# Pieces stored once, a flag from the shift rows, biases folded in column groups, and two steps of the tail on VectorE

### What does this kernel compute?

```python
x = x + 0.5 * ffn(layernorm(x))          # x: 2048 x 128
x = x + attn(layernorm(x))
x = x + 0.5 * ffn(layernorm(x))

def attn(x):                             # 16 heads of 8, pages of 32 rows
    q = x @ wq; lat = x @ w_down; k = lat @ wk_up; v = lat @ wv_up
    q, k = rope(q), rope(k)
    scores = q k^T / sqrt(8), allowed where page(key) <= page(query)
    return softmax(scores) v @ wo

def ffn(x):
    y1 = ln(x + mha(x)) * g1 + b1_ln     # the attention runs over an axis of length 1
    gates = softmax(y1 @ wg); idx = argmax(gates); keep = place in expert < 256
    h = disp @ w1[e] + b1[e]             # 8 experts, no activation between
    y = h @ w2[e] + b2[e]                # so b1 @ w2 + b2 is a constant row of each expert
    return ln(y1 + where(keep, gate * y, 0))
```

### Which lines change?

Pieces: each side of a chunk is stored once (three pieces, one DMA instead of three DMAs with six blocks), and `packed` is loaded in runs, six DMAs a side instead of two; a run of a repeated piece reads its source several times. SyncE now holds back the last two chunks instead of the last one. The flag is taken from the smallest shift row, one reduction over 2048 columns, in place of one reduction per chunk on the query side. b1 by w2 is computed with w2 as the moving operand, in four column groups, from a matrix that holds b1 on diagonals (`b1_wide`), and a product with a constant `sel` brings it to its place. In the tail, VectorE normalises the last group (`M3`) in ScalarE's place, and adds the first half sums of the last four tiles in GpSimd's place.

```diff
-Q_PIECE = (2, 0, 0, 0, 1, 1)
-K_PIECE = (0, 1, 0, 2, 0, 1)
+PIECES = 3
+Q_RUNS = ((0, 3, 1), (0, 2, 1), (0, 1, 1))
+K_RUNS = ((0, 3, 0), (1, 2, 0), (2, 1, 0))
...
+LAST_TILES = 2 * T - GT
...
-        PACK_DMAS, SHIFT_DMAS = 4, 2
-        STORE_DMAS = len(set(Q_PIECE))
-        BOUNDS, BOUND_LINE = 4, 3
-        HELD = 3
+        PACK_DMAS, SHIFT_DMAS = 2 * (len(Q_RUNS) + len(K_RUNS)), 2
+        STORE_DMAS = 1
+        BOUNDS, BOUND_LINE = 3, 3
+        HELD = 2
...
             def load_packed(from_pairs, pairs, c, done):
 
-                for side in range(2):
+                for side, runs in ((1, K_RUNS), (0, Q_RUNS)):
                     for half in range(2):
-                        src = piece_dram[side, c, :, :, half, from_pairs, :].rearrange("b d p n -> (b d) p n")
-                        sp.dma_start(packed[HALF * half:HALF * half + SHIFT_ROW, c, side, pairs, :], src).then_inc(done, 16)
+                        at = HALF * half
+                        for first, n, step in runs:
+                            src = piece_dram[side, c, first:first + (n if step else 1), :, half, from_pairs, :]
+                            if not step:
+                                src = src.to_broadcast([n, HD, PAIRS if pairs == slice(0, PAIRS) else GH // 2, GW])
+                            sp.dma_start(packed[at:at + n * HD, c, side, pairs, :], src).then_inc(done, 16)
+                            at += n * HD
 
             for g in range(G):
                 if g == HELD:
                     sp.wait_ge(branched, 1)
-                for side, pieces in ((1, K_PIECE), (0, Q_PIECE)):
+                for side in (1, 0):
                     w = 2 * g + 1 - side
                     sp.wait_ge(low_piece, w + 1)
-                    for k in range(3):
-                        at = [b for b, of in enumerate(pieces) if of == k]
-                        step = at[1] - at[0] if len(at) > 1 else 1
-                        dst = piece_dram[side, g, at[0]:at[-1] + 1:step, :, :, :, :].rearrange("b d two p n -> (d two p) b n")
-                        src = piece[w][k].unsqueeze(1).to_broadcast([P, len(at), GW])
-                        sp.dma_start(dst, src).then_inc(piece_out[w % 4], 16)
+                    dst = piece_dram[side, g].rearrange("b d two p n -> (d two p) b n")
+                    sp.dma_start(dst, piece_all[w]).then_inc(piece_out[w % 4], 16)
...
                 k = T * n + t
-                pool.wait_ge(pair_ready, k + 1)
...
+                else:
+                    pool.wait_ge(last_quad, k - LAST_TILES + 1)
                 pool.tensor_tensor(q[:, 0:D], q[:, 0:D], q[:, D:2 * D], ALU.add).then_inc(quad_ready, 1)
...
                 ins.then_inc(pair_ready, 1)
+                if k >= LAST_TILES:
+                    dve.wait_ge(pair_ready, k + 1)
+                    dve.wait_ge(z_ready, k - 1)
+                    dve.tensor_tensor(quad[n][:, t % 2, :], pair[n][:, t % 2, 0:2 * D], pair[n][:, t % 2, 2 * D:4 * D],
+                                      ALU.add).then_inc(last_quad, 1)
...
+                    elif step == "M":
+                        dve.wait_ge(ln_rstd[LN1], G * n + g + 1)
+                        for t in range(GT * g, GT * (g + 1)):
+                            ins = dve.tensor_scalar(y[:, t, :], y[:, t, :], mv[:, t, 0:1], rstd[:, t:t + 1],
+                                                    ALU.subtract, ALU.mult)
+                        ins.then_inc(normed[LN1], 1)
...
-            dve.wait_ge(bound, BOUNDS * G)
-            dve.tensor_reduce(bound_q[:], longest[:, 1, :], AX, ALU.max).then_inc(bound, 1)
+            dve.wait_ge(row_ready, G)
+            dve.tensor_reduce(bound_q[:], shift_row[:], AX, ALU.min).then_inc(bound, 1)
...
                         for c in range(FC):
-                            ins = pe.matmul(ps[:, 2, e:e + 1], w2[:, e, c, :], b1_t[:, c, e:e + 1],
-                                            start=(c == 0), stop=(c == FC - 1))
+                            ins = pe.matmul(ps[VC * c:VC * (c + 1), 2, 0:D], b1_wide[:, c, e, :], w2[:, e, c, :], start=(e == 0),
+                                            stop=(e == E - 1), tile_position=(0, VC * c), skip_group_check=True)
...
-                        pe.transpose(ps[0:TE + 1, 2, P:2 * P], b12_all, ident[:]).then_inc(prep_mm, 1)
+                        pe.wait_ge(fold_in, 16 * FOLD)
+                        pe.matmul(ps[0:TE + 1, 2, P:2 * P], sel[:], b1_rows, start=True, stop=False)
+                        pe.matmul(ps[0:TE + 1, 2, P:2 * P], b12_all, ident[:], start=False, stop=True).then_inc(prep_mm, 1)
```

More of the change, by code:

```diff
@@ L36 @@
 SAFE = 40.0
+MARGIN = 0.51
 TINY = 1e-37
 MASKED = -1e30
-Q_PIECE = (2, 0, 0, 0, 1, 1)
-K_PIECE = (0, 1, 0, 2, 0, 1)
+PIECES = 3
+Q_RUNS = ((0, 3, 1), (0, 2, 1), (0, 1, 1))
+K_RUNS = ((0, 3, 0), (1, 2, 0), (2, 1, 0))
 HALF = P // 2
@@ L44 @@
 PAIRS = H // 2
-SHIFT_ROW = len(Q_PIECE) * HD
+SHIFT_ROW = sum(n for _, n, _ in Q_RUNS) * HD
 MASK_ROW = SHIFT_ROW + 3
@@ L163, in build @@
         tri_bf = sb("tri_bf", [P, 2, P], BF16)
+        sel = sb("sel", [P, TE + 1])
         tile_is = sb("tile_is", [TE + 1, GT])
@@ L226, in build @@
         spare = [packed[:, G - 1, i // PAIRS, i % PAIRS, :] for i in range(14)]
-        used_up = [table[:, GW * c + at:GW * c + at + HALF_GW].bitcast(BF16)
-                   for c in range(2) for table in (sin, cos) for at in (0, HALF_GW)]
-        piece = [spare[3 * (i % 4):3 * (i % 4) + 3] for i in range(6)] + [used_up[3 * i:3 * i + 3] for i in range(2)]
+        spare_flat = packed[:, G - 1].rearrange("p b h n -> p (b h) n")
+        piece_all = [spare_flat[:, 3 * (i % 4):3 * (i % 4) + 3, :] for i in range(6)]
+        piece_all += [table[:, 0:3 * HALF_GW].bitcast(BF16).rearrange("p (k n) -> p k n", k=PIECES) for table in (sin, cos)]
+        piece = [[v[:, k, :] for k in range(PIECES)] for v in piece_all]
         square = spare[12:14]
@@ L237, in build @@
         g1_wide = fold[:, 14208:14336]
+        b1_wide = fold[:, 8192:8192 + FC * E * VC].rearrange("p (c e m) -> p c e m", e=E, m=VC)
+        b1_diag = fold[:, 8192:8192 + FC * E * VC].rearrange("p (c x) -> p c x", c=FC)[:, :, 0:E * VC:VC + 1]
+        b1_rows = fold[:, 9216:9344]
         b2_t = fold[:, 13440:13440 + E]
@@ L248, in build @@
         head_of = sb("head_of", [P, H], BF16)
-        longest = sb("longest", [H, 2, G])
+        longest = sb("longest", [H, G])
         bound_k = sb("bound_k", [H, G + 1])
@@ L257, in build @@
         topT = sb("topT", [GH * T, P])
-        piece_dram = nc.dram_tensor("piece_dram", [2, G, len(Q_PIECE), HD, 2, PAIRS, GW], BF16).ap()
+        piece_dram = nc.dram_tensor("piece_dram", [2, G, PIECES, HD, 2, PAIRS, GW], BF16).ap()
         shift_dram = nc.dram_tensor("shift_dram", [H, S], F32).ap()
@@ L280, in build @@
         xb_ready, bias_mm, bias_read = (sem(n) for n in ("xb_ready", "bias_mm", "bias_read"))
-        high_ready, pair_ready, quad_ready, z_ready = (sem(n) for n in
-            ("high_ready", "pair_ready", "quad_ready", "z_ready"))
-        z_part, y1_rows, ones_row = sem("z_part"), sem("y1_rows"), sem("ones_row")
+        high_ready, pair_ready, quad_ready, last_quad, z_ready = (sem(n) for n in
+            ("high_ready", "pair_ready", "quad_ready", "last_quad", "z_ready"))
+        z_part, y1_rows, ones_row, b1_ready = (sem(n) for n in ("z_part", "y1_rows", "ones_row", "b1_ready"))
         x_new = [sem(f"x_new_{after}") for after in ("ffn0", "attn", "ffn1")]
@@ L334, in chunk_of_two @@
             return v[:, GT * (g % 2):GT * (g % 2 + 1), :]
-        SMALL, MHA, ROUTE, FOLD = 4, 6, 4, 2
-        PACK_DMAS, SHIFT_DMAS = 4, 2
-        STORE_DMAS = len(set(Q_PIECE))
-        BOUNDS, BOUND_LINE = 4, 3
-        HELD = 3
+        SMALL, MHA, ROUTE, FOLD = 4, 6, 4, 3
+        PACK_DMAS, SHIFT_DMAS = 2 * (len(Q_RUNS) + len(K_RUNS)), 2
+        STORE_DMAS = 1
+        BOUNDS, BOUND_LINE = 3, 3
+        HELD = 2
         TEMPLATE_DMAS = 2
@@ L370, in _ @@
             sp.dma_start(b2_t, a["b2_t"]).then_inc(fold_in, 16)
+            sp.dma_start(sel[:], a["sel"]).then_inc(fold_in, 16)
             for dst, src in ((lnb[:], a["lnb"].partition_broadcast(P)), (tile_is[:], a["tile_is"]),
@@ L497, in add_experts @@
                 k = T * n + t
-                pool.wait_ge(pair_ready, k + 1)
-                if t >= 2:
-                    pool.wait_ge(z_ready, k - 1)
                 q = quad[n][:, t % 2, :]
-                pool.tensor_tensor(q, pair[n][:, t % 2, 0:2 * D], pair[n][:, t % 2, 2 * D:4 * D],
-                                   ALU.add).then_inc(quad_ready, 1)
-                pool.wait_ge(quad_ready, 2 * k + 1)
+                if k < LAST_TILES:
+                    pool.wait_ge(pair_ready, k + 1)
+                    if t >= 2:
+                        pool.wait_ge(z_ready, k - 1)
+                    pool.tensor_tensor(q, pair[n][:, t % 2, 0:2 * D], pair[n][:, t % 2, 2 * D:4 * D],
```

(42 more changed lines are left out.)

### Where does the old version spend its time?

One profiled execution on the slowest core, in us unless ns is written; L12 is line 12 of the kernel. 1 busy time (PEld: TensorE's weight loads), 2 busy tenths in 40 slices (PEclk: granted clock), 3 DMA queues, 4 the chain that ended last, 5 costly groups with the idle time before them and its releaser, 6 DMA issues.

```text
span 435.4 us, 7550 instructions
## 1 busy us (share of the span) xinstructions
PE 392.5 (90%) x2711; PEld 136.6 (31%) x2715; DVE 191.1 (44%) x733; ACT 326.7 (75%) x462; POOL 130.8 (30%) x204
## 2 busy tenths in 40 slices
PE   7899989688959479999999999999999999999990
PEld 3698433244412112322222312221222222113430
DVE  3855688899922312322324221162332322335344
ACT  1245457376769559999999999999999999984240
POOL 1462778662200001300212210054122420126424
PEclk9989999999979979999999999999999999999996
DMA  6980900002789769000000000000000000000000
GB/s 142 318 302 2 135 2 2 0 1 83 171 220 223 158 192 173 6 2 0 2 2 1 2 2 2 0 2 25 2 2 1 2 26 0 2 2 0 26 0 24
DMA packets 17612, 24.51 MB, mean 56 GB/s; under 512 B 2472, under 2 KB 14440, under 8 KB 16488
## 3 DMA queue, kind: packets, MB, share of 16 engines
q1 hardware_dynamic: 17284, 23.89, 22.7%
q0 software_dynamic: 288, 0.10, 0.1%
HBM read 16.58 MB, written 7.41 MB: 55 GB/s over the span
## 4 chain that ended last, share of the span: by engine, by line
PE 52%; ACT 13%; DVE 11%; issue 11%; POOL 6%; DMA 5%; SPq 2%; ACTq 0%; DVEq 0%; POOLq 0%
PE ps L1294 21%; PE ps L1272 13%; ACT arena L690 11%; PE ps L1105 7%; PE ps L1043 2%; DMA packed<-piece_dram 2%; DVE stats L715 2%; DVE arena L803 2%; PE ps L1059 2%; POOL arena L502 2%; PE ps L1153 2%; PE ps L1160 1%; POOL arena L505 1%; PE ps L1101 1%; DMA x_tm<-in_x 1%
## 5 line engine op out<-in xcount | busy, mean ns | idle before, releaser
L690 ACT ACTIVATE arena<-ps 128x1024 f32<-128x1024 f32 x272 | 253.8, 1062 | 21.5 <-PE ps L1272 20.7
L1294 PE MATMUL ps<-arena,v_st 128*9 128x512 f32 (+3 forms) x1280 | 145.3, 536 | 0.0
L1272 PE MATMUL ps<-packed 51*128 51x512 bf16 (+4 forms) x640 | 94.4, 358 | 16.7 <-issue 8.6
L484 POOL TENSOR_TENSOR rstd<-var_eps,neg_half 128x4 f32<-128x4 f32 x28 | 28.5, 1018 | 142.2 <-DVE var_eps L723 142.2
L1272 PEld LDWEIGHTS ps<-packed 51*128 51x128 bf16 (+1 forms) x640 | 23.4, 94 | 120.1 <-ACT arena L690 96.7
L502 POOL TENSOR_TENSOR arena<-trio 128x256 f32<-128x256 f32 x16 | 11.6, 728 | 103.9 <-DVE trio L803 103.9
L1294 PEld LDWEIGHTS ps<-arena,v_st 128*9 128x9 f32 x1280 | 20.6, 88 | 53.7 <-issue 38.6
L803 DVE SCALAR_TENSOR_TENSOR trio<-ps,arena,trio 128x128 f32<-128x128 f32 x64 | 18.0, 344 | 40.5 <-PE ps L1105 39.0
L1105 PE MATMUL ps<-w,arena 128*128 128x512 f32 x64 | 31.0, 611 | 4.7 <-DVE arena L803 4.7
L1105 PE MATMUL ps<-w,trio 128*128 128x512 f32 x64 | 34.1, 633 | 0.0
L641 ACT ACTIVATE arena<-ps,arena 128x128 f32<-128x128 f32 x64 | 18.0, 367 | 12.8 <-PE ps L1105 7.3
(11 more groups left out here) (139 smaller groups left out, 412.1 us busy)
## 6 DMA issues: line engine op xcount, KB each, us to landing
packed<-piece_dram SPq DMA_DIRECT2D x16, 384.0 KB, 7.4
piece_dram<-packed SPq DMA_DIRECT2D x6, 384.0 KB, 10.1
packed<-in_w1T SPq DMA_DIRECT2D x8, 256.0 KB, 5.0
packed<-in_w SPq DMA_DIRECT2D x8, 256.0 KB, 5.4
trio<-in_rope SPq DMA_DIRECT2D x2, 1024.0 KB, 5.8
piece_dram<-packed SPq DMA_DIRECT2D x6, 256.0 KB, 10.2
packed<-in_template SPq DMA_DIRECT2D x2, 720.0 KB, 12.7
x_tm<-in_x SPq DMA_DIRECT2D x4, 256.0 KB, 5.4
```

The source lines that it names most:

```text
L484: pool.tensor_tensor(rstd[:, t], var_eps[:, t], neg_half[:], ALU.pow).then_inc(ln_rstd[kind], 1)
L690: nc.scalar.activation(pexp[:, n % PB, :], ps[:, at:at + 2, :].rearrange("p b n -> p (b n)"), ACT.Exp, scale=SCALE).then_inc(run.exp_done, 1)
L1272: ins = pe.matmul(ps[:, 2 * (n % SLOTS) + b, col:col + w], tile_of(rows, 1, pair, j), packed[rows, c, 0, pair, q - GW * c:q - GW * c + w], ...
L1294: ins = pe.matmul(ps[32 * h:32 * h + VW, 6 + k % OB, q - GW * c:q - GW * c + w], v_st[:, j, GH * g + h, :], pexp[:, n % PB, 512 * b + col: ...
```

### What were the times without the change?

| what | us |
|---|---|
| median of 3 timed runs (lowest to highest) | 438.69 (436.62 to 439.21) |
| the profiled execution | 437.22 |
| its span | 435.4 |
| TensorE busy / ScalarE busy / VectorE busy / GpSimd busy | 392.5 / 326.7 / 191.1 / 130.8 |
| TensorE busy from 125 to 148 us, and from 148 to 155 | 19.81 and 0.05 |
| TensorE busy from 155 to 395 us | 237.70 |
| DMA share from 105 to 125, 125 to 148, 148 to 155 us | 0.81, 0.83, 0.86 |

### What happened to the run time?

Slower: a run takes 0.53% more time than it did.

The changed kernel took 441.24 us (median of 27 runs, 438.27 to 446.69), the kernel before 439.28 us on the same chips (27 runs, 436.62 to 447.44). The ratio is 1.0053, with a 95% interval of 1.0033 to 1.0073: slower by half a per cent. Single executions of either kernel are now and then 5 to 10 us longer for reasons outside the change; the ratio leaves them out, so it is not the ratio of the medians. The profiled execution took 442.59 us; its span is 440.8 us.

What follows compares the result with a forecast made beforehand. The kernel was taken as bound by DMA from 105 to 155 us and paced by TensorE from 20 to 42 us. Four terms summed to -12.7 us; not all adding up in full, they gave 428 us, range 423 to 434.

Steps and rivals of the forecast that it cites:

- The load: Between 105 and 155 us: chunk 0's store ends 2 us earlier, its load lands 2 to 3 us sooner after: -4.5 us.
- The other side: Twelve short loads move at half rate, chunk 0 starts 2 to 3 us later: about 442 us; chance of slower 0.04.
- The stop at the branch: At 147.70 us TensorE stands 7.25 us; with DMA engines quiet by then, 4.5 us saved, some 3 us left.
- b1 by w2: From 20 to 42 us, TensorE: a third to a half of 0.79 us saved for eight experts: -2.5 us.
- The tail: At the end: normalisation (1.65 us) shorter on VectorE, last half sum (0.72 us) about halved: -1.2 us.
- the fold: The bias term, each expert's b1 product on TensorE from 20 to 42 us: -2.5 us.

### Why was the prediction wrong?

I forecast 428 us, 10 us faster; measured were 441.24 us, half a per cent slower than the kernel before. The main cause is the new load of the pieces. It repeats a piece by a source whose outermost dimension is the repeat, 3 or 2, and towards its end it runs on two to three of 16 DMA engines: while TensorE stood for chunk 0, from 123 to 130 us, the DMA share was 0.16, at 61 GB/s. With only the order of the rows changed, so that the outermost dimension is 8, and the same twelve loads, the same bytes and the same repeated reads, the kernel took 428.89 us. The Trainium skill, page "DMA: Bandwidth & Descriptors", section "Rules for kernel authors", says that "an outermost dim of size c < 16 — e.g. a leading zero-stride broadcast of c copies — confines the whole DMA to at most c engines". This trace agrees with it for the changed kernel (0.16 of 16 engines is 2.6), and the reordered one fits it; a form with the repeats as separate loads of 8 rows gained only part (437.51 us), which that sentence alone does not explain: there a busy engine moved 11 GB/s instead of 18, and why stays open.

- **The load, forecast to bring chunk 0 forward by 4.5 us: wrong, and the step that failed.** The prediction said that the store would end 2 us earlier and that the load, "with half the store traffic beside it", would land 2 to 3 us sooner after that. The store ended even 3.4 us earlier (109.3 us for 112.7), begun at the same time. What failed is the load: I took its bytes and its issue for the whole cost. The issue of twelve loads, priced at 5 us, was about right (6.12 us measured); how each load is spread over the engines was left out, that is, put at nothing. The load took 20.7 us from its first issue instead of 11.7, and chunk 0 began at 130.06 us instead of 124.5: 5.5 us later where I had 4.5 us earlier. TensorE's clock adds nothing to that: after its wait for chunk 0 it was granted 0.50 (1.2 GHz) from 130 to 138 us, but also 0.50 from 122 to 130 us in the reordered kernel and 0.59 from 124.5 to 132.5 in the kernel before. With the rows reordered chunk 0 began at 122.09, so even the well spread load brings 2.4 us, not 4.5, and 1.3 us of them are stores that began earlier.
- **The other side was named; its time came out, in part by luck, and its chance was too small.** The prediction's rival was that "twelve short loads of 8 to 24 partitions move at half the rate", at about 442 us, and slower had a chance of 0.04. The load did move at little more than half the rate (20.7 us for 11.7), but not for being short: twelve loads of the same sizes took 14.1 us with the rows reordered. And the rival's parts are off both ways: chunk 0 began 5.5 us later, not 2 to 3, and the stop at the branch, which it left as long as before, was short. The diff showed the repeat as the outermost dimension, and nothing in the trace of before spoke for a load in this form being as fast as one of 48 rows.
- **The stop at the branch, forecast at -4.5 us: right in mechanism and size.** The stop of 7.25 us was put down to DMA engines busy with chunks 1 and 2, and 3 us were left for the branch. (By the trace it was chunk 2's load alone, issued from 144.51 us; chunk 1's had landed by then.) It is 2.33 us in the changed kernel and 1.86 in the reordered one. With loads and stores as before it is 1.77 us when two chunks are held back and 6.89 us when one is; in the kernel before, with nothing changed but that two are held back, it is 1.74. That the stop is a fetch of instructions no run tested, but the traces fit it: in those of all seven kernels an instruction transfer of 16 KB ends 1.6 to 1.9 us before TensorE goes on. Beside chunk 2's load that transfer began 5.1 us after TensorE's last product (151.4 us, in the kernel before), with the DMA engines quiet 0.6 us after it or sooner. The Trainium skill, page "Runtime: NRT & Kernel Launch", section "Instruction fetch mechanics", says that a taken branch whose target lies outside the loaded window has to fetch it by DMA. The dependence on DMA traffic, 6.89 us for 1.77, agrees with that. In the changed kernel a new wait of 2.90 us for chunk 1's load stood right ahead of the shorter stop.
- **b1 by w2, forecast at -2.5 us: more on TensorE, 1.0 to 1.5 us behind it.** One expert's share fell from 0.79 to 0.36 us, 3.4 us over eight. Of that, TensorE's big products behind this part came 1.0 to 1.5 us earlier in four of the five kernels that have it (42.25 to 42.75 us for 43.79). The stores began 1.3 us earlier in the reordered kernel and in the one with loads as before (104.16 and 104.18 us for 105.50), and 2.2 us earlier in the one with loads as before and one chunk held back (103.35). With the repeats as loads of their own they began 0.9 us later (106.42): there TensorE's granted clock was 0.50 from 33.8 to 40.4 us. In the changed kernel's profile they began at 105.52: from 84 to 91 us its granted clock was 0.51, so nearly at the lower level of 1.2 GHz (0.81 in the reordered kernel), and two products took 2.05 us where they had taken 1.10. TensorE had been busy for 5.31 of the 8 us before, just as in the kernel before, which kept 1.00; nothing here says why the clock fell.
- **The tail, forecast at -1.2 us: right.** From the last 32 products of the attention to the end of the span it is 39.0 us in the reordered kernel (388.51 to 427.5) and 40.1 in the kernel before (395.34 to 435.4). In the changed kernel's profile it was 40.6 us, since 16 products took 8.83 us instead of 7.13: from 421.9 to 425.4 us the granted clock was 0.53, with TensorE busy for 4.96 of the 5.9 us before. In the reordered kernel, with 4.52 of 5.3 us busy before them, the same products ran at 1.00; so nothing here ties this dip to the change.

The sum of the four terms, 12.7 us, was reduced to a forecast of 428 us. Reordered, the same change gives 428.89: the gains of the branch, the fold and the tail are there, and in the changed kernel the load took them back. That 428.89 lies so near to 428 is partly luck: load and fold together were to bring chunk 0 forward by 7 us, and brought 2.4. Between the profiled executions of the changed and the reordered kernel lie 13.3 us (440.8 for 427.5); some 3 us of them are the two stretches at the lower clock, and the rest is chunk 0's and chunk 1's loads and the store of chunk 3 behind chunk 2's.

### What carries over to other kernels?

Price a DMA by its bytes, its issue and the number of engines that it is spread over; where a source repeats data, look which dimension is outermost. Here, with 8 in place of 3 or 2, the kernel took 428.89 us for 441.24. A low DMA share while an engine waits for DMA (0.16 here) is a reason to ask how the transfer is spread before the memory is blamed. A branch in the middle of a kernel was cheap here when no bulk transfer was in flight beside it (1.7 to 2.3 us for some 7), so place such transfers behind it.

### What did the runs show of the hardware?

- Some two DMA engines moved 48 GB/s (share 0.12), for each about as much as in the stores of the kernel before (383 GB/s over all 16, 107 to 110 us). With more engines busy on a load of these rows each moved less: 133 GB/s at a share of 0.45 in the reordered kernel, 165 GB/s at 0.90 with loads as before and nothing beside it (129.5 to 138.5 us), so 25, 18 and 11 GB/s for a busy engine. Why was not tried.
- Issuing one load took 0.51 us on average in the changed kernel (6.12 us for 12), 0.65 us with the rows reordered (7.85 us for 12, the same bytes), and 0.34 us with the repeats as loads of their own (6.18 us for 18).
- The chain's last piece at the branch was 1.7 to 2.3 us with the DMA engines nearly idle (3.50 us with the repeats as loads of their own, where it starts at the branch itself) and 6.9 to 7.3 us beside a bulk transfer. TensorE itself stood 1.9 to 3.3 us there in the five kernels of the first case, and 8.3 and 8.6 us in the two of the second.
